# A decoder block on one core: two stores moved to ScalarE, partition sums in bf16, new issue orders

## The edit

The stores of x2 (`st_x2`, the rows after the self block) and of the output (`st_out`) are issued by ScalarE instead of SyncE. `ones` and `tiny` become bf16, and the sums over partitions multiply the upper half of each fp32 word, read as bf16. The lists of all five engines are new; SyncE's and TensorE's are shown, the other three are rewritten in the same way.

```diff
-        css, cbits, ones = sb("css", [P, 1]), sb("cbits", [P, 1], I32), sb("ones", [P, P])
-        xss, xbits, tiny = sb("xss", [P, 1]), sb("xbits", [P, 1], I32), sb("tiny", [P, 1])
+        css, cbits, ones = sb("css", [P, 1]), sb("cbits", [P, 1], I32), sb("ones", [P, P], BF16)
+        xss, xbits, tiny = sb("xss", [P, 1]), sb("xbits", [P, 1], I32), sb("tiny", [P, 2], BF16)
...
         SP_STEPS = steps("""
-            ld_kp:1@5 st_qpl:0@4 ld_qp:1@5 turn_xd:0@8 turn_x:0@1 ld_x2r:0@7 ld_qp:0@4 ld_x:0@0
-            st_out:0@8 st_sh1:0@2 st_kpl:0@4 ld_sh1:0@2 ld_kp:0@4 st_sh2:0@5 st_x2:0@3 ld_xr:0@2
-            ld_sh2:0@5 turn_parts:0@1 ld_cx:0@3 turn_parts:1@1""")
+            st_qpl:0@4 turn_x:0@1 ld_xr:0@2 ld_x2r:0@7 ld_qp:0@4 ld_x:0@0 st_sh1:0@2 st_kpl:0@4
+            ld_sh1:0@2 ld_kp:0@4 st_sh2:0@5 ld_sh2:0@5 ld_qp:1@4 turn_parts:0@1 ld_kp:1@4
+            turn_parts:1@1 ld_cx:0@3 turn_xd:0@7""")
...
         ACT_STEPS = steps("""
...
+            layer_devs:2@8 probs:9@6 layernorm:0@3 square:0@1 layernorm:2@8 st_out:0@8 layer_devs:1@7
...
+            st_x2:0@3 xd_high:0@7 probs:3@5 x_high:0@0 context_out:0@4 probs:4@5 ctx_square:0@3
...
         PE_STEPS = steps("""
-            cross_scores_T:10@6 proj_k:2@1 proj_k:3@1 cross_scores:14@5 proj_v:0@1 proj_v:1@1
-            self_scores_T:0@2 cross_scores_T:11@6 cross_scores:15@5 proj_v:2@1 proj_v:3@1
-            self_scores_T:1@2 cross_scores_T:12@6 cross_scores:0@4 cross_pv:3@6 self_pv:0@2
-            self_scores_T:2@2 cross_scores_T:13@6 self_pv:1@2 cross_scores:1@4 self_scores_T:3@2
-            cross_pv:4@6 self_pv:2@2 cross_scores:2@4 cross_scores_T:14@6 self_pv:3@2 cross_pv:5@6
-            cross_scores_T:15@6 cross_scores:3@4 cross_pv:6@6 context_T:0@4 cross_scores_T:0@5
-            x_sum:0@0 cross_pv:7@6 cross_scores:4@4 cross_scores_T:1@5 proj_o:0@2 proj_o:1@2
-            cross_scores:5@4 cross_scores_T:2@5 proj_o:2@2 proj_o:3@2 cross_scores:6@4
-            cross_scores_T:3@5 self_scores:0@1 self_scores:1@1 ctx_sum:0@3 cross_pv:0@5
-            cross_scores:7@4 cross_scores_T:4@5 self_scores:2@1 ffn:0@7 ffn:1@7 cross_scores_T:5@5
-            cross_scores:8@4 ffn:2@7 ffn:3@7 cross_scores_T:6@5 cross_scores:9@4 proj_q:0@0
-            self_scores:3@1 cross_scores_T:7@5 cross_scores:10@4 proj_q:1@0 proj_q:2@0
-            cross_scores_T:8@5 cross_scores:11@4 proj_q:3@0 proj_k:0@0 proj_k:1@0 cross_scores:12@4
-            cross_scores_T:9@5 cross_pv:1@5 cross_pv:2@5 cross_scores:13@4""")
+            cross_scores_T:9@6 cross_scores:11@5 proj_q:2@1 proj_q:3@1 proj_k:0@1 cross_scores:12@5
+            cross_pv:1@6 cross_pv:2@6 cross_scores:13@5 cross_scores_T:10@6 proj_k:1@1 proj_k:2@1
+            cross_scores_T:11@6 cross_scores:14@5 proj_k:3@1 self_scores_T:0@2 proj_v:0@1
+            cross_scores_T:12@6 cross_scores:15@5 proj_v:1@1 self_scores_T:1@2 proj_v:2@1
+            cross_scores:0@4 cross_scores_T:13@6 proj_v:3@1 cross_pv:3@6 cross_scores_T:14@6
+            cross_scores:1@4 self_pv:0@2 self_scores_T:2@2 self_pv:1@2 cross_scores_T:15@6
+            cross_scores:2@4 self_scores_T:3@2 cross_pv:4@6 self_pv:2@2 self_pv:3@2 cross_pv:5@6
+            cross_scores_T:0@5 cross_scores:3@4 x_sum:0@0 cross_pv:6@6 cross_scores_T:1@5
+            cross_pv:7@6 cross_scores:4@4 cross_scores_T:2@5 context_T:0@4 proj_o:0@2
+            cross_scores:5@4 cross_scores_T:3@5 proj_o:1@2 proj_o:2@2 cross_scores:6@4
+            cross_scores_T:4@5 proj_o:3@2 self_scores:0@1 self_scores:1@1 cross_scores_T:5@5
+            cross_scores:7@4 cross_pv:0@5 ctx_sum:0@3 ffn:0@7 cross_scores_T:6@5 cross_scores:8@4
+            ffn:1@7 self_scores:2@1 cross_scores_T:7@5 cross_scores:9@4 ffn:2@7 ffn:3@7
+            self_scores:3@1 cross_scores_T:8@5 cross_scores:10@4 proj_q:0@0 proj_q:1@0""")
...
-            def st_x2(b, _):
-                sp.wait_ge(s_ln[0], b.n(1, 1))
-                sp.sem_inc(passed_sp, 1)
-                sp.dma_start(x2_d[b.idx()], x2[:]).then_inc(d_x2_stored, 16)
...
+            def st_x2(b, _):
+                act.wait_ge(s_ln[0], b.n(1, 1))
+                act.sem_inc(passed_act, 1)
+                act.dma_start(x2_d[b.idx()], x2[:]).then_inc(d_x2_stored, 16)
+
+            def st_out(b, _):
+                act.wait_ge(s_ln[2], b.n(1, 1))
+                act.sem_inc(passed_act, 1)
+                act.dma_start(out[b.idx()], yout[:]).then_inc(d_out, 16)
...
-                t.matmul(at("xt")[:, 0:1], ones[:], xss[:], start=True, stop=False)
-                t.matmul(at("xt")[:, 0:1], ones[:], tiny[:], start=False, stop=True).then_inc(bank_full[BANK["xt"]], 1)
+                t.matmul(at("xt")[:, 0:1], ones[:], xss[:].bitcast(BF16)[:, 1:2], start=True, stop=False)
+                t.matmul(at("xt")[:, 0:1], ones[:], tiny[:, 0:1], start=False, stop=True).then_inc(bank_full[BANK["xt"]], 1)
...
-                t.matmul(at("ct")[:, 0:1], ones[:], css[:], start=True, stop=False)
-                t.matmul(at("ct")[:, 0:1], ones[:], tiny[:], start=False, stop=True).then_inc(bank_full[BANK["ct"]], 1)
+                t.matmul(at("ct")[:, 0:1], ones[:], css[:].bitcast(BF16)[:, 1:2], start=True, stop=False)
+                t.matmul(at("ct")[:, 0:1], ones[:], tiny[:, 0:1], start=False, stop=True).then_inc(bank_full[BANK["ct"]], 1)
```

More of the change, by code:

```diff
@@ L153, in post_ln_decoder_kernel @@
         pv_unit, pv_free = sem("pv_unit_done"), sem("pv_free")
-        passed_sp, passed_pool, passed_dve = sem("passed_sp"), sem("passed_pool"), sem("passed_dve")
+        passed_act, passed_sp, passed_pool, passed_dve = sem("passed_act"), sem("passed_sp"), sem("passed_pool"), sem("passed_dve")
         s_oTh, s_xdh, s_xdl = sem("s_oT_high"), sem("s_xd_high"), sem("s_xd_low")
@@ L192, in post_ln_decoder_kernel @@
         POOL_STEPS = steps("""
[L193 to L197, removed]
-        ACT_STEPS = steps("""
[L199 to L204, removed]
@@ L205, in post_ln_decoder_kernel @@
-        DVE_STEPS = steps("""
[L206 to L212, removed]
@@ new lines, in post_ln_decoder_kernel @@
+            part_low:0@1 mask:0@2 mask:1@2 rope_sum:1@1 mask:2@2 mask:3@2 quant_round:0@7
+            quant_round:1@7 part_low:1@1 oT_low:0@2 quant_round:2@7 xd_low:0@7 x_scale:0@0
+            cross_scale:0@6 cross_scale:1@6 x_low:0@0 ctx_scale:0@3 context_low:0@3 layer_mean:0@2
+            layer_mean:2@7 layer_rstd:0@2 layer_rstd:2@7 mean_square:0@0 layer_mean:1@6
+            layer_rstd:1@6 query_low:0@2 rope_sum:0@0 mean_square:1@0 quant_unit:0@6""")
+        ACT_STEPS = steps("""
+            layer_devs:2@8 probs:9@6 layernorm:0@3 square:0@1 layernorm:2@8 st_out:0@8 layer_devs:1@7
+            query_high:0@3 probs:10@6 layernorm:1@7 probs:11@6 square:1@1 self_probs:0@2 probs:12@6
+            part_high:0@1 self_probs:1@2 probs:13@6 value:0@1 probs:14@6 self_probs:2@2 x_square:0@0
+            self_probs:3@2 part_high:1@1 probs:15@6 probs:0@5 oT_high:0@2 probs:1@5 probs:2@5
+            st_x2:0@3 xd_high:0@7 probs:3@5 x_high:0@0 context_out:0@4 probs:4@5 ctx_square:0@3
+            probs:5@5 probs:6@5 context_high:0@3 probs:7@5 layer_devs:0@2 probs:8@5""")
@@ new lines, in post_ln_decoder_kernel @@
+        DVE_STEPS = steps("""
+            cross_max:1@4 cross_turn:0@6 quant_magic:0@7 cross_max:2@4 self_recip:0@2 ctx_inv:0@4
+            self_norm:0@2 cross_max:3@4 cross_max:4@4 x_exp:0@0 cross_max:5@4 cross_turn:1@6
+            cross_max:6@4 add_self:0@2 self_max:0@1 self_max:1@1 cross_max:7@4 ctx_exp:0@3
+            cross_max:8@4 self_max:2@1 cross_max:9@4 add_ffn:0@7 self_max:3@1 cross_max:10@4
+            self_shift:0@1 cross_max:11@4 add_cross:0@6 cross_max:12@4 rope_terms:0@0 cross_max:13@4
+            cross_max:14@4 quant_scale:0@6 cross_max:15@4 cross_shift:0@4 cross_max:0@3
+            rope_terms:1@0""")
@@ L465, in turn_xd @@
                 sp.dma_start_transpose(xdT[:], xd[:].rearrange("p a d -> p (a d)")).then_inc(d_xdT, 16)
[L467 to L470, removed]
             run(sp, SP_STEPS, {
@@ L474, in _ @@
                 "ld_kp": ld_kp, "ld_qp": ld_qp, "turn_parts": turn_parts, "turn_x": turn_x, "st_sh1": st_sh1, "ld_sh1": ld_sh1,
-                "st_sh2": st_sh2, "ld_sh2": ld_sh2, "st_x2": st_x2, "ld_x2r": ld_x2r, "turn_xd": turn_xd,
-                "st_out": st_out})
+                "st_sh2": st_sh2, "ld_sh2": ld_sh2, "ld_x2r": ld_x2r, "turn_xd": turn_xd})
             sp.wait_ge(d_out, 16 * BATCH)
@@ L732, in xd_high @@
                 a.activation(xd[:, 0, :], yq[:], ACT.Copy).then_inc(s_xdh, 1)
+            def st_x2(b, _):
[6 more added lines that the diff above has]
+                act.dma_start(out[b.idx()], yout[:]).then_inc(d_out, 16)
             run(act, ACT_STEPS, {
+                "st_x2": st_x2, "st_out": st_out,
                 "probs": probs, "layernorm": layernorm, "layer_devs": layer_devs, "x_square": x_square, "x_high": x_high, "square": square,
@@ L955, in _ @@
             pe.wait_ge(u_wsum, 1)
```

(4 more changed lines are left out.)

## What the kernel has to compute

```python
def reference(x, ctx, Wqkv, q_norm_w, k_norm_w, Wo, Wffn):   # x, ctx: 64 x 128 x 512 fp32
    # 1 causal self attention, 16 heads of 32
    q, k, v = split(x @ Wqkv, 3); q = rope(rmsnorm(q, q_norm_w)); k = rope(rmsnorm(k, k_norm_w))
    o = softmax(mask(q @ k.T * 32 ** -0.5)) @ v
    x = layernorm(x + o @ Wo)
    # 2 cross attention: the 128 rows are cut in 8 heads of 16 rows, over the 512 columns
    qk = einsum('bdm,bdn->bmn', x_heads, ctx_heads) * 16 ** -0.5        # 512 x 512 a head
    x = layernorm(x + einsum('bmn,bcn->bcm', softmax(qk), ctx_heads))
    # 3 ffn: rows and weights quantised to fp8 e4m3 by blocks of 128 and back, then multiplied
    return layernorm(x + dequant(quant(x)) @ dequant(quant(Wffn)).T)
```

## Baseline

| | |
|---|---|
| time, median of 2 | 2736.43 us (2735.64 to 2737.21) |
| profiled execution, time / span | 2741.84 / 2740.1 us |
| PE (TensorE) busy | 2488.1 us, 91% |
| DVE (VectorE) | 2203.3 us, 80% |
| ACT (ScalarE) | 2074.7 us, 76% |
| POOL (GpSimd) | 1670.0 us, 61% |
| mean granted clock of TensorE | 0.971 |

### One profiled run, no edit

One profiled execution on the slowest core, in us unless ns is written; L12 is line 12 of the kernel. 1 busy time (PEld: TensorE's weight loads), 2 busy tenths in 40 slices (PEclk: granted clock), 3 DMA queues, 4 the chain that ended last, 5 costly groups with the idle time before them and its releaser, 6 DMA issues.

```text
span 2740.1 us, 67073 instructions
## 1 busy us (share of the span) xinstructions
PE 2488.1 (91%) x19220; PEld 992.2 (36%) x19220; DVE 2203.3 (80%) x3525; ACT 2074.7 (76%) x3097; POOL 1670.0 (61%) x2586
## 2 busy tenths in 40 slices
PE   0679999999999999999999999999999999998874
PEld 0333333343334333333333333433333333433211
DVE  5258888888888888888888888888888888888651
ACT  2237787788888888888888888888888888887553
POOL 1454666666666666666667666666666666765322
PEclk9889999999999999999999999999999999999876
DMA  2345554544454445444554445544544454544211
GB/s 88 66 103 121 119 125 114 129 123 121 119 129 119 128 112 131 121 128 112 127 128 125 115 119 132 123 118 122 128 119 123 117 131 120 130 115 115 71 41 28
DMA packets 610637, 312.01 MB, mean 114 GB/s; under 512 B 469504, under 2 KB 551424, under 8 KB 610560
## 3 DMA queue, kind: packets, MB, share of 16 engines
q1 hardware_dynamic: 610560, 311.06, 45.1%
HBM read 124.80 MB, written 85.46 MB: 77 GB/s over the span
## 4 chain that ended last, share of the span: by engine, by line
PE 65%; SPq 11%; DMA 9%; issue 5%; DVE 5%; POOL 3%; ACT 2%; ACTq 0%; POOLq 0%; DVEq 0%
PE bank L983 25%; PE pv L1112 13%; PE mx L1085 8%; PE st L1099 7%; DMA xdT<-xd 7%; SPq L414 5%; PE bank L1048 2%; PE bank L1030 2%; PE bank L975 2%; PE bank L1051 2%; DVE nm L811 2%; SPq L388 2%; SPq L398 1%; PE bank L968 1%; SPq L379 1%
## 5 line engine op out<-in xcount | busy, mean ns | idle before, releaser
L811 DVE TENSOR_REDUCE nm<-mx 128x2 f32<-128x1024 f32 x1024 | 1248.5, 1219 | 248.7 <-PE mx L1085 241.9
L645 ACT ACTIVATE pp<-st,esc 128x1024 f32<-128x1024 f32 x1024 | 1139.3, 1113 | 341.8 <-PE st L1099 339.1
L1112 PE MATMUL pv<-pp,vT 128*32 128x512 f32 x4096 | 550.3, 622 | 1.2 <-DVE o2t L906 0.9
L983 PE MATMUL bank<-w_h,xsT 128*128 128x512 f16 x1536 | 525.0, 384 | 9.3 <-DMA xsT<-xs 6.3
L1085 PE MATMUL mx<-kp,qp 48*128 48x512 f16 x2048 | 400.7, 388 | 36.9 <-DVE nm L811 34.4
L1099 PE MATMUL st<-qp,kp 50*128 50x512 f16 x2048 | 401.2, 388 | 25.0 <-ACT pp L645 25.0
L983 PE MATMUL bank<-w_l,xsT 128*128 128x512 f16 x768 | 293.0, 381 | 0.0
L983 PE MATMUL bank<-wf_h,xdT 128*128 128x512 f16 x512 | 180.2, 394 | 83.2 <-DMA xdT<-xd 83.1
L983 PEld LDWEIGHTS bank<-w_h,xsT 128*128 128x128 f16 x1536 | 150.1, 98 | 278.2 <-issue 131.1
L534 POOL TENSOR_SCALAR neg_mean<-total 128x1 f32<-128x1 f32 x192 | 36.5, 190 | 329.3 <-DVE yout L938 207.2
L558 POOL TENSOR_SCALAR_AFFINE_SELECT p<-p 128x512 f32<-128x512 f32 x256 | 168.3, 657 | 108.1 <-ACT p L695 103.1
(11 more groups left out here) (166 smaller groups left out, 4614.1 us busy)
## 6 DMA issues: line engine op xcount, KB each, us to landing
qp<-q_rows SPq DMA_DIRECT2D x256, 96.0 KB, 2.3
kp<-k_rows SPq DMA_DIRECT2D x256, 96.0 KB, 2.2
xb<-x SPq DMA_DIRECT2D x64, 256.0 KB, 2.8
xr<-x SPq DMA_DIRECT2D x64, 256.0 KB, 2.7
x_rows<-x SPq DMA_DIRECT2D x64, 256.0 KB, 2.1
cx<-ctx SPq DMA_DIRECT2D x64, 256.0 KB, 3.0
q_rows<-qpl SPq DMA_DIRECT2D x64, 256.0 KB, 2.3
k_rows<-kpl SPq DMA_DIRECT2D x64, 256.0 KB, 2.0
```

The lines of the kernel that those rows point to most:

```text
L645: a.activation(pp[:, unit % PB, 2 * l:2 * (l + 1), :], st[:], ACT.Exp, scale=esc[b.i][:])\
L811: v.tensor_reduce(cols, mx[:], AX.X, ALU.max, negate=True).then_inc(mx_free, 1)
L983: last = t.matmul(at(name)[:], lin[:, KC * lo + part, :], w[:, part, cols], start=(part == 0 and i == 0), stop=(part == KC - 1 and i == 2))
L1112: last = t.matmul(pv[32 * j:32 * j + 2 * XD, :], vT[b.i][:, i, GROUPS * j + g, :], pp[:, unit % PB, j, :], start=(i == 0), stop=(i == KC - 1))
```

## A guess before measuring

The prediction took TensorE as the bound; the xd wait (about 1.0 us), sums (0.6) and tile forms (0.1) made 1.7 us a slot, some 105 us, 2630 us. A third taken back gave 2665 us, range 2615 to 2720.

## On the chip

The kernel now needs 3.4% less time.

The changed kernel takes 2646.01 us (median of 2, 2642.07 to 2649.95) against 2736.43 us: a ratio of 0.9664, 95% interval 0.9622 to 0.9706. The profiled span is 2640.3 us.

What follows compares the result with a forecast made beforehand.

Steps and rivals of the forecast that it cites:

- TensorE sets the pace: Mid-run, TensorE is busy 37.79 of a 38.56 us slot, so only shortening its queue or removing its waits counts.
- The wait for the transpose goes with its new place: First ffn product's wait for transposed xd, about 1.0 us a slot, goes or nearly goes with turn_xd about 1.4 us earlier.
- The sums give 0.6 us: Sums over partitions on TensorE: fp32 holds about 0.53 and 0.48 us a slot, bf16 about 0.4 together, saving 0.6.
- Fewer changes between tile forms give 0.1 us: TensorE's new order has nearly as many changes between tile forms, worth 0.1 us.
- The two terms: The wait for transposed xd, about 1.0 us a slot, and the sums over partitions, 0.6 us.
- A third taken back for waits on maxima and exponentials: A third of the gain taken back: mx and st have one buffer each, so waits for cross_max and probs return.
- The full sum of 1.7 us a slot: All gains together before the deduction: 1.7 us of 38.56, some 105 us over 64 slots, giving 2630 us.
- the forecast of 71 us: The gain left after taking back a third, with the kernel predicted at 2665 us.
- The fear: The new order puts waits for cross_max or probs on TensorE; 1.9 us or more a slot gives 2745 us.
- Moving the stores off SyncE helps a little: Moving two stores of 0.37 us each off SyncE's queue helps a little.

## Looking back

### Why the prediction was right

The main cause of the 90 us: TensorE, which has next to no idle time in the slot, lost a wait of 1.04 us a slot for the transposed rows of the ffn (37.3 us over 36 slots before, nothing after) and 0.7 us of its own work in the two sums over partitions. In the mean slot TensorE's idle time fell from 1.05 to 0.14 us and its busy time from 37.80 to 37.11, together 1.60 us. Point by point:

- **TensorE sets the pace, so each saving of its time counts: right for the changed kernel, not for the kernel before.** In the old orders the bf16 sums alone saved 0.67 us of TensorE's time and the wait for the transpose grew by 0.70 us; what held the slot there was the DMA that TensorE waited for. In the changed kernel it is busy 37.07 of 37.20 us in a typical slot. With the sums put back in fp32 the kernel took 2696.44 us, 50 us more, and the slot 0.73 us more, which is TensorE's extra busy time (37.85 against 37.11 us).
- **The wait for the transpose goes with its new place, some 1.4 us earlier: right for the whole change, but not by that place alone.** Before, the transpose was issued a median of 1.7 us after its input was ready; in the changed kernel 0.2 us after. With only the transpose moved earlier in the old lists, the kernel took 2703.17 us, 1.2% under before instead of the 2.3% that 1.0 us in 64 slots gives. The load of q behind it became late and TensorE waited 0.4 us a slot for that. With the transpose put behind the stores of q in the changed kernel it took 2676.43 us, 30 us more.
- **The sums give 0.6 us: a little small, 0.73 measured.** The prediction left 0.4 us for the bf16 sums; they hold TensorE 0.13 and 0.06 us.
- **Fewer changes between tile forms give 0.1 us: not found.** With fp32 sums in both, TensorE is busy 37.80 us a slot in the old orders and 37.85 in the new.
- **The two terms were added as if they were independent: right only within the new orders.** Put into the kernel before by themselves, the bf16 sums made it slower, 2763.91 us (ratio 1.0114, interval 1.0088 to 1.0141). TensorE came to the ffn earlier, its wait grew from 1.04 to 1.74 us, and after such waits the granted clock fell in 11 of 38 slots. With the bf16 sums and the earlier transpose, in otherwise old orders, it took 2696.44 us, the wait being on the load of q, 0.77 us a slot.
- **A third taken back for waits on maxima and exponentials: wrong in its reason.** The new orders have no such wait in TensorE's matmuls in 2000 us. Its weight loads did wait for exponentials, 122.9 us over 217 times between 800 and 2200 us against 45.4 us over 72 before, but behind matmuls that were running, and the slot did not grow. VectorE at 91% of the slot (33.86 of 37.20 us) was no bound. The full sum of 1.7 us a slot, put at 105 us in 64 slots (the product is 109), compares with 1.60 us a slot, 99.8 us between the profiled spans and 90 us between the medians; the forecast of 71 us was too careful. The fear had some ground: reordering the scores in the changed kernel with one exponential shifted brought back 1.15 us a slot of just that wait, and 2738.36 us.
- **Moving the stores off SyncE helps a little: wrong.** Their engine is not what counts; where the output's store stands counts far more than a little. With both stores on SyncE and the output's behind the load of kp, the kernel took 2638.06 us (ratio 0.9654, interval 0.9635 to 0.9672), as fast as the changed one. With the output's store behind the load of x instead, where it stood in the old list, it took 2712.15 us, because SyncE stood 2.7 us for the last layernorm with the shifts of the self attention queued behind. So taking this store out of its old place was worth 66 to 74 us in the new orders, which the forecast had down only as a little help. With the stores moved to ScalarE alone in the old lists, at places of my choosing, it took 2809.85 us: ScalarE's wait for its own layernorm, 0.77 us a slot, was there, as was a wait of VectorE of 1.26 us for the slower landing of x2.

So the sum came out because the new lists fit each other as a whole, and not because its terms could be had one by one. The forecast had no term for how far the other new orders are needed; that the sum held as well as it did is in so far luck. Which smallest set of moves would suffice stays open: three steps from the old lists (the transpose of xd, the load of q, and ctx_square, all with bf16 sums) ended at 2754.79 us, with the next wait, 1.6 us a slot, on the transposed keys.

### What to carry to other kernels

Where several in-order lists feed one saturated engine, the worth of a saving is read from the cycle that it stands in: if a DMA list that waits for that engine sets the pace of a stretch, time saved inside the stretch becomes wait, and must be bought together with an earlier issue. A wait in a DMA list costs whatever is queued behind it, so put the store of a late result where the queue is idle anyway; moving it four steps was worth 74 us here, and moving it to another engine nothing measurable. Changed a step at a time, such lists show the next wait after each step: three steps in a row here removed the wait that they aimed at and met a new one.

### What the runs showed of the hardware

- TensorE's granted clock fell from the upper to the lower level (0.66 as the mean over 5 us) after a wait of only 1.93 us, while the wait one slot earlier, 2.09 us long, passed at 1.00 in that same kernel, the one with the bf16 sums alone. From 780 to 2320 us of the three kernels in which the clock fell there, all 41 falls came within a few us behind a wait of TensorE of 1.41 to 2.23 us; 61 waits of 1.40 to 2.20 us there had no fall behind them, no shorter wait had one, and in the kernels without a fall no wait was longer than 1.53 us. What tells a wait with a fall from one without is open. With the bf16 sums alone, a slot with such a fall was about 1.9 us longer (40.67 against 38.79).
- In this kernel a store of 256 KB issued while a DMA transpose was on its way landed late. The store of x2 took a median of 4.0 us from issue to landing when ScalarE issued it in the changed kernel, and 2.0 to 2.1 us from SyncE in all nine profiles where SyncE issued it. ScalarE's queue by itself does not do it: the store of the output, of the same size, took 2.0 us from ScalarE in the same kernel and 2.1 to 2.4 from SyncE. In each of the five kernels with the store of x2 on ScalarE it went out while the transpose of ks was on its way, and in the median it landed within 0.2 us of that transpose; in the nine others no transpose was under way when it was issued. Whether the transpose alone does it, or all that is in flight then, was not separated. The rows of the changed kernel stand below, first the issues from 400 to 2400 us with the median time to landing last, then one issue of SyncE and one of ScalarE.
- In these unsettled loops the slot wavers from one to the next (38.25 to 39.31 us in the kernel before), while two kernels in which TensorE never waits repeat it: 37.19 or 37.20 us in 39 of 40 slots with the output's store on SyncE behind the load of kp, and 37.98 or 37.99 in all 39 with the sums back in fp32. The changed kernel repeats it less well, with 37.2 us in 24 of 39 slots and up to 37.44 in the others, TensorE being busy that much longer; why is open.

```profile
x_rows<-x ACTq DMA_DIRECT2D x54, 256.0 KB, 4.0
out<-yout ACTq DMA_DIRECT2D x53, 256.0 KB, 2.0
```

```profile
1338.14 2.28 SPq L414 DMA_TRANSPOSE ks<-qkn  x1
1339.64 0.34 ACTq L726 DMA_DIRECT2D x_rows<-x  x1
```
